# First load of the score weights, layer-norm statistics in the first turn, and the order of GpSimd's sums in a cross-attention and expert kernel

### Which function is being tuned?

```python
x = x + xattn(layernorm(x), ctx)     # both directions of attention, one gate between them
x = x + ffn(layernorm(x))
# xattn: gate * char2sub + (1 - gate) * sub2char, gate = sigmoid([char2sub, sub2char] @ Wg.T + bg)
# ffn(h): h + shared_mlp(h) + sum of the top-2 experts, weighted by normalised sigmoid(h @ gate_w + gate_b)
# mlp(h): (silu(h @ wg) * (h @ wu)) @ wd
```

### Which lines change?

The identity and interpolation matrix (`cst`) goes from the first place of ScalarE's load queue to the first place of SyncE's. The score weights `aw` become the first load of ScalarE's queue, and group 0 of x goes from SyncE's first place to ScalarE's second. VectorE computes the statistics of groups 6 and 7 in turn 0 behind `up_mul(0, 3)`, no longer ahead of the normalisation of group 2. GpSimd computes the scalars of groups 4 and 5 in the preamble and those of groups 6 and 7 in turn 0; in that turn the sum and the norm scalars of group 1 come ahead of the residual of group 0.

```diff
@@ sync
-            load_x(0, 0, GB)
+            sp.dma_start(cst[:], const_in[:, 0:256]).then_inc(s_cst, 16)
             sp.wait_ge(s_pad, 1)
             load_ctx(0, 0, GB)
@@ gpsimd
             ln2(0)
-            ln1(4, NG)
+            ln1(4, 6)
             base(2)
 
             for t in range(NG):
-                if t == 0:
-                    residual(0)
                 if t + 1 < NG:
                     mix_sum(t + 1)
                     ln2(t + 1)
+                if t == 0:
+                    residual(0)
+                    ln1(6, NG)
                 if t + 3 < NG:
                     base(t + 3)
@@ scalar
-            act.dma_start(cst[:], const_in[:, 0:256]).then_inc(s_cst, 16)
             act.dma_start(aw[:, 0:4, :], attn_w[:, 0:512].rearrange("p (n d) -> p n d", n=4)).then_inc(s_aw[0], 16)
+            act.dma_start(x_all[:, 0:GB, :], x[0:GB].rearrange("b p d -> p b d")).then_inc(s_xin[0], 16)
@@ vector
             one_hot(0)
-            ln1_stats(6, NG)
             normalise(2)
             mix(1, 1)
@@ vector, turn t
                 up_mul(t, 2)
                 up_mul(t, 3)
+                if t == 0:
+                    ln1_stats(6, NG)
                 if t + 2 < NG:
                     z_rest(t + 2)
                 up_mul(t, 4)
```

### Where does the old version spend its time?

One profiled execution on the slowest core, in us unless ns is written; L12 is line 12 of the kernel. 1 busy time (PEld: TensorE's weight loads), 2 busy tenths in 40 slices (PEclk: granted clock), 3 DMA queues, 4 the chain that ended last, 5 costly groups with the idle time before them and its releaser, 6 DMA issues.

```text
span 159.0 us, 3663 instructions
## 1 busy us (share of the span) xinstructions
PE 147.9 (93%) x1210; PEld 143.4 (90%) x1210; DVE 112.5 (71%) x410; ACT 101.6 (64%) x281; POOL 79.7 (50%) x141
## 2 busy tenths in 40 slices
PE   7998979569799899999999999999999999999993
PEld 7988979458699899999999989999999999999992
DVE  6358779796886888758775788568857676855381
ACT  3178677637789889648863895478739547925200
POOL 3340534218600399149513970399039717988080
PEclk9999999999999999999999999999999999999999
DMA  5799900000290074007500570039005802914802
GB/s 155 218 344 237 217 20 0 2 4 0 70 198 4 6 165 101 4 4 169 128 4 2 138 165 4 0 87 207 12 0 130 177 0 68 213 26 113 188 4 66
DMA packets 10413, 14.51 MB, mean 91 GB/s; under 512 B 1243, under 2 KB 8859, under 8 KB 9371
## 3 DMA queue, kind: packets, MB, share of 16 engines
q1 hardware_dynamic: 10107, 13.89, 37.2%
q10 hardware_dynamic: 288, 0.39, 0.9%
HBM read 13.10 MB, written 1.18 MB: 90 GB/s over the span
## 4 chain that ended last, share of the span: by engine, by line
PE 76%; ACT 9%; DVE 7%; POOL 3%; issue 3%; POOLq 0%; DVEq 0%; ACTq 0%
PE Y L931 18%; PE GU L776 9%; PE GU L778 9%; PE GU L777 9%; PE GU L782 3%; PE BQ L887 3%; PE BQ L931 3%; PE BT L827 2%; PE BK L776 2%; PE BT L828 2%; PE BQ L839 2%; PE BQ L846 2%; PE BQ L848 1%; PE BK L778 1%; PE BK L777 1%
## 5 line engine op out<-in xcount | busy, mean ns | idle before, releaser
L313 POOL TENSOR_TENSOR hid<-wbs,mul 128x256 f32<-128x256 f32 x60 | 42.7, 749 | 5.3 <-PE Y L931 4.9
L630 DVE TENSOR_TENSOR mul<-GU,sil 128x256 f32<-128x256 f32 x64 | 26.7, 421 | 16.6 <-ACT sil L416 16.1
L416 ACT ACTIVATE sil<-GU 128x256 f32<-128x256 f32 (+1 forms) x72 | 26.4, 381 | 6.2 <-PE GU L778 6.0
L931 PE MATMUL Y<-wd,hid 128*128 128x128 f32 x252 | 29.9, 275 | 0.0
L931 PEld LDWEIGHTS Y<-wd,hid 128*128 128x128 f32 x252 | 29.0, 192 | 0.0
L301 POOL TENSOR_TENSOR x<-s2c,xc 128x256 f32<-128x256 f32 x8 | 5.9, 732 | 32.3 <-DVE xc L563 32.3
L776 PE MATMUL GU<-hT_hi,wg_hi 128*128 128x256 f32 x64 | 19.6, 306 | 1.0 <-DVE mul L630 1.0
L778 PE MATMUL GU<-hT_hi,wu_lo 128*128 128x256 f32 x64 | 18.1, 283 | 0.0
L776 PE MATMUL GU<-hT_hi,wu_hi 128*128 128x256 f32 x64 | 18.1, 282 | 0.0
L778 PE MATMUL GU<-hT_hi,wg_lo 128*128 128x256 f32 x64 | 18.0, 281 | 0.0
L777 PE MATMUL GU<-hT_lo,wg_hi 128*128 128x256 f32 x64 | 18.0, 281 | 0.0
(11 more groups left out here) (180 smaller groups left out, 407.4 us busy)
## 6 DMA issues: line engine op xcount, KB each, us to landing
wbs<-w_rows SPq DMA_DIRECT2D x16, 512.0 KB, 5.6
out<-yout SPq DMA_DIRECT2D x8, 128.0 KB, 6.0
x_all<-x SPq DMA_DIRECT2D x4, 128.0 KB, 5.7
wg<-wg_in SPq DMA_DIRECT2D x1, 512.0 KB, 7.4
wu<-wu_in SPq DMA_DIRECT2D x1, 512.0 KB, 8.4
x_all<-x SPq DMA_DIRECT2D x1, 512.0 KB, 8.8
wd<-wd_in SPq DMA_DIRECT2D x1, 512.0 KB, 6.6
c_all<-ctx_in SPq DMA_DIRECT2D x4, 120.0 KB, 5.7
```

Of the source, the lines that this page charges most:

```text
L313: tt(hid[:, f % 2, c - 1, :], wbs[:, f % 2, c - 1, :], mul[:, f % 2, c - 1, :], ALU.mult)\
L416: fn(sil[0:p, c % GR, :], GU[c % GR][0:p, 0:N], ACT.Silu).then_inc(s_sil, 1)
L630: tt(mul[:, f % 2, c - 1, :], GU[c % GR][:, N:2 * N], sil[:, c % GR, :], ALU.mult).then_inc(s_mul, 1)
L931: last = mm(out_bank(f)[:, b * 128:(b + 1) * 128], src[:, b * 128:(b + 1) * 128], wd[:, c, :], start=(c == 0 and b == 0), stop=(c == NF - ...
```

### How fast was the old version?

| what | value |
| --- | --- |
| median of 3 runs | 160.6 us (160.28 to 160.78) |
| the profiled execution: time, span | 160.83 us, 159.0 us |
| TensorE busy | 147.9 us (93%) |
| VectorE busy | 112.5 us (71%) |
| ScalarE busy | 101.6 us (64%) |
| GpSimd busy | 79.7 us (50%) |
| first loads, issue to landing | identity 2.7 us, score weights 3.4 us |

### Did it help?

The edit saved 0.94% of the run time.

The kernel takes 158.97 us (158.79 to 159.17, 4 runs) against 160.44 us (160.26 to 160.78, 4 runs): ratio 0.9906, 95% interval 0.9882 to 0.9931, which is 1.1 to 1.9 us less. The profiled execution took 159.17 us with a span of 157.3 us, against 160.83 and 159.0 before.

The account below looks back on a forecast made before the run. TensorE, busy 93% of the span, was taken to wait in the first turn for a chain on VectorE and GpSimd. Loads 0, statistics 1.06 and sum wait 0.59 gave 1.65 us less: 159.0 us, 158.4 to 159.9 in 8 of 10 cases.

Parts of the forecast that it names:

- VectorE's 1.06 us ahead of the normalisation: First turn: statistics of the last two groups precede the normalisation TensorE idles 1.52 us for; moving them saves 1.06 us.
- VectorE's wait of 0.59 us for GpSimd's sum of group 1: First turn: the sum queues behind four groups' scalars (about 3.2 us) and the residual; removing that wait saves 0.59 us.
- The residual behind the sum: First turn, GpSimd: with two groups' scalars done early and this order, the sum is in time; part of the 0.59 us.
- The loads, counted as 0: Load phase: warm-up matmuls occupy TensorE until 6.09 us, so earlier score weights save nothing; later x costs nothing; sum 0.
- about fits: Load phase: x comes perhaps 0.7 to 1 us later, its normalised tiles start only at 7.93 us; no cost counted.
- No cost for the moved statistics, and the shift lasts: Later in the first turn: 1.06 us of VectorE work fits idle times of 0.50 and 1.16 us; later turns follow TensorE.
- The way to slower: Load phase and first turn: x lands 1.4 us too late, moved statistics give back 1.06 us: 161.4 us; slower 0.04.

### Why was the prediction right?

The kernel takes 158.97 us; 159.0 was predicted, by a gain of 1.65 us (1.06 + 0.59). The main cause of the gain is the split of the layer-norm statistics of the last two groups: with that split alone, loads and residual as before, the kernel takes 159.24 us against 160.54 (ratio 0.9916, interval 0.9891 to 0.9941; with everything changed 0.9906, interval 0.9882 to 0.9931). It acts at two places of the passage into the first turn. The trace gives their worth as the time from VectorE's one-hot step, which stands just ahead of the place in question, to its normalisation of group 2's probabilities, and from there to TensorE's restart.

*VectorE's 1.06 us ahead of the normalisation.* The prediction said that the statistics stand ahead of the normalisation for which TensorE idles 1.52 us. Right: the time from the one-hot step to the normalisation fell from 1.38 to 0.35 us, by 1.03, and TensorE's idle time there from 1.52 to 0.51 us. With GpSimd's two edits but VectorE's statistics left in place, that 1.38 us stayed (1.39) and the kernel took 159.84 us against 160.45, 0.3 to 1.0 us less; with everything changed it was 1.1 to 1.9 us less.

*VectorE's wait of 0.59 us for GpSimd's sum of group 1.* The prediction said that this sum queues behind the normalisation scalars of four groups and the residual. Right, a little small: from the normalisation to TensorE's restart the time fell from 6.86 to 6.17 us, by 0.69. The idle time in the profile understates the wait, since the statistics behind it, when nothing holds them, start 0.07 us before the end of the product ahead of them (38.76 against 38.83 us). What the prediction left out is why that queue was late: the scalars were one job, and it waited for VectorE's statistics until 35.29 us; split, its first half starts at 31.72 us. Both together make 1.72 us in the traces (8.24 to 6.52), and the measured times, 1.1 to 1.9 us, hold that and the predicted 1.65.

*The residual behind the sum.* The prediction named the split and the new order as one step. They are two ways to remove one wait: the order alone shortened the way from the normalisation to the restart by 0.69 us and the time by 0.1 to 1.0 us, while beside the split it adds nothing measurable: with the split and the residual still first, GpSimd idles 1.83 us before the sum.

*The loads, counted as 0.* Right: alone they measured a ratio of 1.0006 (0.9990 to 1.0022). TensorE's warm-up matmuls hide the score weights, which landed by 5.02 us in every trace; the shortest warm-up ended at 5.22. That later x "about fits" was not worked out and held narrowly: the scalars for its tiles had been ready 1.79 us early, and with the change this fell to 0.62. In the trace of the loads alone the warm-up ended 0.87 us earlier than in the one read for the prediction, and there the tiles of group 0 waited 0.54 us for their scalars. The times do not show those 0.54 us, so the term of 0 stands; that it would stand with a short warm-up too was not foreseen.

*No cost for the moved statistics, and the shift lasts.* Right: from the restart to the router's matmuls, with the statistics in between, it takes 3.89 us against 3.91, and from the restart to the one-hot step of the last group, late in the kernel, 95.47 us against 95.44.

*The way to slower*, with x late and products held up by the statistics, did not come about: x came 1.0 us later, where its tiles had 1.79 us to spare, and the moved statistics held nothing up that shows. What the prediction did not see is another one: GpSimd's residual, moved in time, can run into VectorE's normalisation. With GpSimd's split alone (VectorE and the residual as before) it did: the normalisation took 1.16 us instead of 0.69, and the kernel was 0.05 to 0.6 us slower than before. With the residual put behind the sum as well, the normalisation took 0.69 us and the kernel was 0.3 to 1.0 us faster. The full change avoids it, since its normalisation comes 1 us earlier and the residual 6 us later.

What stays open: the trace with GpSimd's split alone still shows 0.22 us of gain in the first turn, while the times show a small loss. In that trace the gain is lost in the last turn, where VectorE waits for the last load of expert weights: it landed 6.76 us after its issue, against 6.52 before. That load took 6.38 to 6.99 us in the seven traces. Why it differs, and whether it explains the other executions, of which there is no trace, is not shown.

### What carries over to other kernels?

Find the one engine whose order holds the critical consumer, and ask of each instruction ahead of that consumer when its result is first needed; here work for far later groups that stood there cost its full duration, 1.03 us, and put behind the restart of the busiest engine it cost nothing. When two edits aim at one wait, price the wait once. When work moves on GpSimd, look at what VectorE does at the new time: a move that shortens a queue can place an operation on top of one that is on the chain, as GpSimd's split alone did here.

### What was not expected of the hardware?

VectorE and GpSimd held each other up in some of their overlaps. In the kernel with GpSimd's split alone, VectorE's normalisation (two inputs) took 1.16 us with GpSimd's residual begun 0.11 us before it, against 0.69 otherwise, and ended 0.54 us after the residual (36.36 against 35.82). In the kernel with the whole split and nothing else, a VectorE step on 4 elements begun 0.01 us after the residual took 0.75 us, against 0.16, and ended with it (36.15 and 36.12). The other way round, a GpSimd step of 4 elements in the kernel after took 0.66 us when it began 0.08 us after the normalisation (34.14 to 34.80, the normalisation ending at 34.75), against 0.20 us in the kernel with GpSimd's two edits alone, where the normalisation came later:

```profile
34.06 0.69 DVE L545 TENSOR_TENSOR probn<-prob,rinv 128x512 f32<-128x512 f32 x1
34.14 0.66 POOL L276 TENSOR_TENSOR nb<-onec,tm 128x4 f32<-128x4 f32 x1
```

Not every overlap did this: in the kernel after, VectorE's four statistics begun 0.27 us into the residual (41.32 against 41.05) took 0.86 us, as they did before with GpSimd idle.

The Trainium skill, page "SBUF — State Buffer", section "SBUF: two separate sides", describes this: the two engines share a pair of ports under an exclusive lock, which a VectorE operation needs if it has two inputs in on-chip memory or runs in a mode that uses two ports; whichever engine starts first keeps it for the whole instruction, and the other blocks. In these traces the later one ended after the first in all three cases, by 0.54, 0.03 and 0.05 us, which agrees. Two things stay unshown: the step on 4 elements has one input, and no view tells whether it ran in such a mode; and the normalisation ended 0.54 us after the residual, less than the 0.69 it takes alone, so by the recorded times a part of it was not blocked.

The load phase is not the same length in each execution. The 22 warm-up matmuls took 5.06 us in the trace before and 4.19 in the one with the loads alone: before, they started 0.21 us apart from the second on, while there the last ones started 0.11 us apart, from 4.17 us on. The granted clock reads 1.00 in both, so the profile does not tell why. What follows can shift with them: in the kernel with GpSimd's order alone the normalisation of group 2 began 0.95 us earlier than before (34.29 against 35.24), though nothing ahead of it was edited. Two spans can so differ by nearly 1 us for reasons that have no part in the change, and by up to 0.6 us more by the last load of expert weights (6.38 to 6.99 us); stretches between two events of the same trace were the safer measure.
